# Keeping four experts' split weights in DRAM between two mixtures

## What was changed

At the end of SyncE's part of the first mixture, four DMAs write the high and low parts of `w1` and `w2` of experts 4 to 7 to DRAM, each after a number of tiles (4, 11, 18, 25). In the second mixture GpSimd issues four DMAs that bring them back straight into their places, ahead of its bias loads; the raw loads, casts and subtractions of experts 4 to 7 are gone there. Counts of semaphores follow, and two waits for the bias rows are dropped, one in VectorE's routing and one ahead of the gathers.

```diff
+        kept1_d = nc.dram_tensor("kept_w1", (2, P, E - WR - 1, KD, F1), F32R, kind="Internal").ap()
+        kept2_d = nc.dram_tensor("kept_w2", (2, P, E - WR - 1, JI, D), F32R, kind="Internal").ap()
+        def keeps(n):
+            return n == 0 and begun(1) > 0
+        def whole_low(n):
+            return E * (n + 1) if not begun(n) else E * n + WR + 1
+        def pool_in(n):
+            return 32 * (n + 1) + 64 * sum(begun(m) > 0 for m in range(n + 1))
...
             for e in range(WR + 1, E):                     # moe_sync
-                weights(e)
+                if not begun(n):
+                    weights(e)
+            if keeps(n):
+                sp.wait_ge(m_wl, E * (n + 1))
+                for m, (kept, w) in enumerate(((kept1_d, w1h), (kept1_d, w1l), (kept2_d, w2h), (kept2_d, w2l))):
+                    sp.wait_ge(m_os, NT * n + 4 + 7 * m)
+                    sp.dma_start(kept[m % 2].bitcast(F32), w[:, WR + 1:].bitcast(F32)).then_inc(m_b, 16)
+                sp.wait_ge(m_b, small_in(n) + 64)
...
-            for e in range(WR + 2 - (begun(n) > 0), E):    # moe_scalar, moe_vector
-                weights(e)
+            for e in range(WR + 2, E):
+                if not begun(n):
+                    weights(e)
...
-            v.wait_ge(m_bg, 32 * (n + 1))                  # moe_vector
...
+            if begun(n):                                   # moe_gpsimd
+                for m, (kept, w) in enumerate(((kept1_d, w1h), (kept1_d, w1l), (kept2_d, w2h), (kept2_d, w2l))):
+                    g.dma_start(w[:, WR + 1:], kept[m % 2]).then_inc(m_bg, 16)
             g.wait_ge(m_bb, 35 * n + 35)
...
-            g.wait_ge(m_bg, 32 * (n + 1))
...
-            pe.wait_ge(m_wl, E * (n + 1))                  # moe_tensor
-            pe.wait_ge(m_bg, 32 * (n + 1))
+            pe.wait_ge(m_wl, whole_low(n))
+            pe.wait_ge(m_bg, pool_in(n))
```

More of the change, by code:

```diff
@@ L282, in begun, with small_in @@
             return NCH - 1 if k > 0 and stages[k - 1][:-1] == "attn" else 0
+        def keeps(n):
[4 more added lines that the diff above has]
+            return 32 * (n + 1) + 64 * sum(begun(m) > 0 for m in range(n + 1))
+        def small_in(n):
+            return 80 * (n + 1) + 64 * sum(keeps(m) for m in range(n))
         def raw_of(e):
@@ L353, in moe_scalar @@
             s.activation(bb[:].rearrange("p e f -> p (e f)"), ident[:, 0:1].to_broadcast([P, E * (F1 + D)]), ACT.Copy, scale=0.0).then_inc(m_bb, 1)
-            s.wait_ge(m_b, 80 * (n + 1))
+            s.wait_ge(m_b, small_in(n))
             s.copy(bhi[:, F1:F1 + D], b2raw[:])
@@ L446, in moe_vector @@
             v.wait_ge(m_rp, PRODUCTS * n + NCH + 1)
-            v.wait_ge(m_b, 80 * (n + 1))
+            v.wait_ge(m_b, small_in(n))
             late = range(CT * begun(n), TILES)
@@ L539, in moe_vector @@
             v.scalar_tensor_tensor(out=id_out[:], in0=id_f[:, 1, :], scalar=1.0, in1=id_f[:, 0, :], op0=ALU.subtract, op1=ALU.add).then_inc(m_row, 1)
-            for e in range(WR + 2 - (begun(n) > 0), E):
-                weights(e)
+            for e in range(WR + 2, E):
+                if not begun(n):
+                    weights(e)
             def gates(m):
@@ L546, in gates @@
                     v.wait_ge(m_rt, routed("cut2", n))
-                    v.wait_ge(m_wl, E * (n + 1))
+                    v.wait_ge(m_wl, whole_low(n))
                 for k in range(3):
@@ L641, in logits @@
                 i.then_inc(m_rp, 1)
-            pe.wait_ge(m_b, 80 * (n + 1))
+            pe.wait_ge(m_b, small_in(n))
             for j in range(F1 // P):
```

## The computation

```python
logits = x @ gate_w.T + gate_b
top_vals, top_idx = jax.lax.top_k(logits, TOP_K)      # 2 of 8 experts
routing = softmax(top_vals)
for e in range(E):
    h = x @ w1[e].T + b1[e]                            # 256 -> 512
    x_glu, x_lin = h[:, 0::2], h[:, 1::2]
    y = x_glu * sigmoid(1.702 * x_glu) * (x_lin + 1.0)
    ye = y @ w2[e].T + b2[e]                           # 256 -> 256
    out = out + ye * we[:, None]                       # we: this expert's share of the routing
```

## The kernel as it stood

| what | before |
|---|---|
| time, median of 3 runs | 2635.42 us (2635.4 to 2640.15) |
| profiled execution, its time | 2634.61 us |
| profiled execution, its span | 2632.8 us |
| PE, DVE, ACT, POOL busy | 90%, 65%, 51%, 43% of the span |
| the second mixture begins | 1000.99 us (first instruction of its queue) |
| its tile loop begins | 1044.55 us |
| DMA read, written | 114.53 MB, 20.94 MB |

### Profiler output for the unedited kernel

One profiled execution on the slowest core, in us unless ns is written; L12 is line 12 of the kernel. 1 busy time (PEld: TensorE's weight loads), 2 busy tenths in 40 slices (PEclk: granted clock), 3 DMA queues, 4 the chain that ended last, 5 costly groups with the idle time before them and its releaser, 6 DMA issues. The chain is left out here.

```text
span 2632.8 us, 44981 instructions
## 1 busy us (share of the span) xinstructions
PE 2357.4 (90%) x15959; PEld 1837.2 (70%) x15959; DVE 1699.6 (65%) x3422; ACT 1351.9 (51%) x2729; POOL 1133.2 (43%) x1015
## 2 busy tenths in 40 slices
PE   4985899999999994978989999889979999998799
PEld 3874555665666553866877777677778887886688
DVE  7548786776777716547555997879855545555443
ACT  4433345555555563433238886868655544444322
POOL 2553111211112111555316773746466677777232
PEclk9997899999999995998999999999999999999999
DMA  5224001000000003233000000000023333333200
GB/s 171 77 90 123 20 11 36 16 20 20 16 25 9 16 20 121 78 106 140 1 15 1 1 5 5 1 9 1 25 101 101 90 98 106 104 104 105 86 9 25
DMA packets 79941, 138.65 MB, mean 53 GB/s; under 512 B 27360, under 2 KB 48568, under 8 KB 78832
## 3 DMA queue, kind: packets, MB, share of 16 engines
q0 software_dynamic: 26512, 74.12, 9.4%
q1 hardware_dynamic: 53216, 61.65, 7.4%
HBM read 114.53 MB, written 20.94 MB: 51 GB/s over the span
## 5 line engine op out<-in xcount | busy, mean ns | idle before, releaser
L1634 ACT ACTIVATE PT<-ps 128x512 f32<-128x512 f32 (+3 forms) x640 | 300.5, 535 | 269.3 <-PE ps L1354 268.6
L2618 POOL DMA_INDIRECT KV<-kv_scratch,sidx x288 | 275.2, 956 | 113.4 <-issue 90.2
L35 PE MATMUL ps<-KIh,qih 128*128 128x512 f32 (+2 forms) x640 | 246.5, 385 | 45.9 <-DVE Isc L2118 35.3
L1496 DVE TENSOR_REDUCE xn<-ps 128x1 f32<-128x512 f32 x384 | 243.1, 684 | 67.8 <-PE ps L1339 65.6
L2181 POOL TENSOR_TENSOR part_sum<-part_sum,rlp 128x1024 f32<-128x1024 f32 (+7 forms) x138 | 241.0, 1746 | 95.8 <-ACT rlp L2011 94.7
L36 PE MATMUL ps<-KIl,qih 128*128 128x512 f32 (+2 forms) x640 | 239.3, 374 | 0.0
L37 PE MATMUL ps<-KIh,qil 128*128 128x512 f32 (+2 forms) x640 | 238.9, 373 | 0.0
L2118 DVE SCALAR_TENSOR_TENSOR Isc<-ps,iw,Isc 128x1024 f32<-128x1024 f32 (+7 forms) x198 | 191.9, 969 | 56.4 <-ACT ps L2035 52.8
L2035 ACT ACTIVATE ps<-ps,iwa 128x1024 f32<-128x1024 f32 (+7 forms) x222 | 188.0, 864 | 33.8 <-PE ps L37 33.4
L35 PEld LDWEIGHTS ps<-KIh,qih 128*128 128x128 f32 x640 | 124.3, 194 | 87.2 <-issue 65.8
L931 POOL TENSOR_TENSOR fyl<-fy,fyh 128x512 fp32r<-128x512 f32 x64 | 84.9, 1327 | 183.8 <-ACT fyh L811 183.8
(11 more groups left out here) (397 smaller groups left out, 6802.9 us busy)
## 6 DMA issues: line engine op xcount, KB each, us to landing
cs<-in_rope SPq DMA_DIRECT2D x20, 512.0 KB, 4.2
ycomb<-y_rows SPq DMA_DIRECT2D x16, 512.0 KB, 5.5
w1raw<-in_w SPq DMA_DIRECT2D x14, 512.0 KB, 5.5
KV<-kv_scratch,sidx POOLq DMA_INDIRECT x288
w2raw<-in_w SPq DMA_DIRECT2D x14, 256.0 KB, 6.4
xn_rows<-xnr SPq DMA_DIRECT2D x5, 512.0 KB, 4.9
wir<-in_wi SPq DMA_DIRECT2D x1, 2176.0 KB, 10.3
X<-in_x SPq DMA_DIRECT2D x1, 2048.0 KB
```

The source lines that it names most:

```text
L35: pe.matmul(out, lhs[0], rhs[0], start=start, stop=False)
L1496: v.tensor_reduce(part, o, AX_X, ALU.max).then_inc(a_free, 1)
L1634: s.activation(PT[:, rnd % 2, hh, lo:CH], ps[:, BANK[kind, u, j, r, hh % 2], lo:CH], ACT.Exp, scale=SCALE).then_inc(a_exp, 1)
L2618: g.indirect_dma_start(ring(k, m), None, a["kv_scratch"], bass.IndirectOffsetOnAxis(sidx[:, t % 2, at:at + 1], 0)).then_inc(rows_in[k % RB ...
```

## Expected

It took PE's wait for weights in the second mixture as the limit: about 6 us to gain, nearly all given back by shared transfers, and 0 to 1 us in the first mixture; about 1 us gained, 2634.5 us, range 2628 to 2642.

## On the chip

Run time went up by 0.72%.

The kernel became slower: 2658.54 us (median of 6 runs, 2647.03 to 2664.12) against 2635.95 us (median of 6, 2635.4 to 2641.14). The ratio of the two kernels, estimated from all runs, is 1.0072, 95% interval 1.0047 to 1.0097: about 19 us (12 to 26), a little less than the 22.6 us between the medians. The profiled execution of the changed kernel took 2649.16 us (span 2647.4 against 2632.8), near the lower end of the six, so its trace shows 14.6 us of a median loss of 22.6.

The account below looks back on a forecast made before the run.

Parts of the forecast that it names:

- Without the splits that end just ahead of it, the second mixture's loop could start about 6 us sooner.: Second mixture, before the tile loop: with nothing left to split, start at about 1038 or 1039, not 1044.55 us.
- Both queues get equal parts, so the routing moves by about 6 us and the loop starts where it did.: Second mixture's loads: kept and raw weights share equally, loop starts near 1044 us, the gain nearly all given back.
- The strongest way to the other side: Second mixture's loads: raw rows get a fifth, loop 5 us later, 2641 us; slower by over 0.2% had chance 0.26.
- In the first mixture gathers and scatters run some tiles ahead, so 0 to 1 us.: First mixture's tile loop: 6 MB written in four parts well apart were expected to cost 0 to 1 us.
- A 27% busy share leaves room for the writes.: First mixture: DMA engines 27% busy during the tiles in which 6 MB are written, so 0 to 1 us expected there.

Follow-up runs that it names:

- the writing alone: Against the changed kernel: first mixture still writes the 6 MB, second splits raw weights as before and reads nothing back; 2650.17 us, ratio to before 1.0037.
- the reading alone: Against the changed kernel: no writes; the four DMAs bring the same bytes in the same long rows from the raw input weights; 2647.51 us, ratio to before 1.0022.

## Looking back

### Why the prediction was wrong

The main cause of the loss: the change put 6 MB of writes and 6 MB of reads beside transfers on which the loops wait, and both held those up. The kernel took 11.7 us more than before with the writing alone (2650.17 against 2638.45) and 9.1 more with the reading alone (2647.51), together nearly the 22.6 us that the whole change cost. The forecast was 2634.5 us, about 1 us gained, with a range up to 2642; measured were 2658.54.

- *Without the splits that end just ahead of it, the second mixture's loop could start about 6 us sooner.* Right. With the reads held back until expert 3's raw weights had landed, and no writes, the loop started 6.7 us sooner after its stage's start, and the kernel took 5.3 us less than before.
- *Both queues get equal parts, so the routing moves by about 6 us and the loop starts where it did.* This step failed. The DMA engines served the two loads packet for packet (60 against 64 in 3 us), and a packet of the kept weights is a row of 16 KB, one of the raw weights 4 or 2 KB, so the raw loads got 17% of the engines. In the profiled execution the fourth expert's cast came 14.6 us later after the stage's start, the routing 13.7, the loop 7.0. With the same bytes read in rows of 4 and 2 KB, and no writes, the loss was gone (2639.65 us, ratio 0.9996): there the raw queue got 42% of the engines, the routing came 5.8 us later, and the loop started within 0.9 us of where it did, as the step has it.
- *The strongest way to the other side: the engines alternate by row, the routing moves by 11 us and the loop by 5, 2641 us.* The mechanism was the right one for the second mixture, and undersized: 13.7 and 7.0 us in the trace. The forecast's own numbers give more than 11: with a fifth of 392 GB/s the raw loads end only about when all 8.3 MB have come, after 21 us in place of 6, an estimate. It should have been the likeliest case and not the tail; both row sizes could be read from the shapes.
- *In the first mixture gathers and scatters run some tiles ahead, so 0 to 1 us.* This step failed, and cost the most. GpSimd issues a gather only behind the scatter of an earlier tile, about one tile before the transpose that needs it: the tenth was issued at 86.03 us and due at 89.64, and in the kernel before a gather lands after 2.9 us in the median and 3.9 at most. That leaves next to no slack. The last scatter of the first mixture came 7.6 us late in the profiled execution of the changed kernel, and 12.6 to 12.9 us late in those of three other kernels that wrote the same four parts after the same tiles; why it was less in the first is not known. In two of these, beside the first 2 MB write, the queue of gathers and scatters moved not one packet from 86 to 90 us, whether the write went in rows of 16 KB or of 1 KB. TensorE ran dry (the tenth transpose waited 2.92 us in the changed kernel), and from 94 to 96 us the granted clock stood at 0.50 of full, with 6 matmuls in place of 13.
- *A 27% busy share leaves room for the writes.* That was read from a mean. What counted was the length of one write against one gather's lead: in the traces six writes of 1 MB cost 3.8 us in the first mixture, the same 6 MB with two writes of 2 MB 12.6 (the run times of these two, 2646.16 and 2650.17 us on different chips, do not tell them apart), and 3 MB written before the first scatter at most 0.4. The same kernel wrote its other 3 MB with the last gather still to come, and lost nearly 8 us there.

What stays open: why a write to DRAM stops the other queue for microseconds while a load shares with it. Row size is ruled out, and so is the gather as such, since gathers moved beside a load in the kernel before (47 packets beside 92 in 2 us). The queues' descriptors and the memory behind them were not told apart. Beside each of the writes that cost most, a scatter, which is itself a write to DRAM, stood ahead of the gather in its queue, so it is not shown that a gather alone would have been held up. Nor does a trace show an execution of the changed kernel at its median: the profiled one lies near the lower end, and the part of the median loss beyond its 14.6 us is covered only by the medians of the two parts alone. The two remedies that worked, writes of 1 MB and reads held back, were not measured together; their parts alone (5.7 us lost, 5.3 gained) would about cancel, an estimate.

### What to carry to other kernels

Before a large transfer is put beside small ones on which a loop waits, compare the row sizes of the two queues, since the queue of short rows got the smaller part here (17% of the engines), and hold the large one back by a semaphore until the loads that something waits for have landed; here that turned 9.1 us lost into 5.3 gained. Read the slack of a prefetch from when it is issued and when it is needed, not from the number of its buffers: six buffers were one tile of lead here. Cut writes beside such a loop into pieces shorter than that lead, or put them where nothing is due: pieces of 1 MB still cost 3.8 us in all, 3 MB where no gather was due at most 0.4.

### What the runs showed of the hardware that was not expected

A write of 2 MB from SBUF to DRAM on one queue kept another queue, of gathers and scatters, from moving any packet between 86 and 90 us, in rows of 16 KB and of 1 KB alike, while two loads on the same two queues took turns packet for packet. The Trainium skill, "DMA: Bandwidth & Descriptors", section "Queues, rings and completion order", has the engines go round all queues with work by packet; the loads here agree (182 against 178 packets in 3 us), the write in these 4 us does not (1275 against none). The pause need not last as long as the write: in rows of 1 KB, from 90 to 93 us, the held queue moved 93 packets beside 705 of the write.

A wait of TensorE for a gather was followed by a stretch at half the clock: with 2.92 us of waiting, the scatters of the changed kernel fell 4 us behind, and in the stretch from 94 to 96 us the granted clock was 0.50.
